# Gate input on VectorE, the second convolution ahead of the last instance's weighted sum, tanh and update one turn later

### Which function is being tuned?

```python
def _effm(x, w_hw, b_hw, gn_w, gn_b, w_b1, b_b1, a_b1, w_b2, b_b2, a_b2, w_cat, b_cat):
    gx = x.reshape(bg, cg, h, w)                       # groups of 32 channels, 32x32 pixels
    hw = concatenate([mean(gx, axis=3), mean(gx, axis=2)])
    hw = einsum('oi,bilk->bolk', w_hw, hw) + b_hw
    x_h, x_w = split(hw)
    gate = gx * sigmoid(x_h) * sigmoid(x_w)
    x1 = (gate - mean(gate)) * rsqrt(var(gate) + EPS) * gn_w + gn_b
    br1 = prelu(conv2d(gx, w_b1, b_b1, padding=1), a_b1) + gx
    br2 = prelu(conv2d(gx, w_b2, b_b2, padding=2, dilation=2), a_b2) + gx
    x2 = einsum('oi,bihw->bohw', w_cat, concatenate([br1, br2])) + b_cat
    x11 = softmax(mean(x1, axis=(2, 3)))
    x21 = softmax(mean(x2, axis=(2, 3)))
    weights = einsum('gc,gchw->ghw', x11, x2) + einsum('gc,gchw->ghw', x21, x1)
    return gx * sigmoid(weights)

x = x + _effm(group_norm(x), ...)    # layer 0
x = x + _effm(group_norm(x), ...)    # layer 1, x is (4, 1024, 32, 32) f32
```

### What does the change do?

The gate's input moves from GpSimd to VectorE, with new waits. The gate's columns move up in GpSimd's turn. TensorE runs all of an instance's convolution parts, and then the weighted sum of the instance before. ScalarE's tanh and final stage and VectorE's kappa and update work on instance n - 2 in turn n, no longer on n - 1. The order of the other stages in the turns of VectorE and ScalarE changes too, and the lists ahead of and behind the loop are adapted.

```diff
             def normalise(n):
                 need(pool, "xnew", n - 4)
+                need(pool, "wsum", n - 3)
...
-            def gate_input(n):
-
-                need(pool, "negm", n)
-                need(pool, "xs", n)
-                g.tensor_scalar(hwin[n.n % 4][:], xs[n.n % 4][:], 1.0 / W, sm("negm", n),
-                                ALU.mult, ALU.add).then_inc(sem("hwin"), 1)
...
             def gate_columns(n):
                 need(pool, "gx", n)
+                need(pool, "pre_c", n - 2)
...
-                       (deviation, 1), (normalise, 1), (half_scale, 1), (gate_input, 0), (gate_columns, 0),
-                       (totals, 0), (gate_input, 1)],
-                      [(gate_mean, 0), (deviation, 2), (half_scale, 2), (gate_rstd, 0), (totals, 1), (normalise, 2),
-                       (low, 2), (gate_columns, 1), (gate_input, 2)],
+                       (deviation, 1), (normalise, 1), (half_scale, 1), (gate_columns, 0), (totals, 0)],
+                      [(gate_mean, 0), (gate_columns, 1), (gate_rstd, 0), (deviation, 2), (half_scale, 2),
+                       (totals, 1), (normalise, 2), (low, 2)],
...
-                      [(slope2, -1), (square_x, 2), (gates, 1), (square_gate, 0), (exponent, -1),
-                       (slope1, 0), (high, 2), (tanh_weights, -1), (final, -1)],
-                      [(slope2, -1), (square_gate, 0), (exponent, -1), (slope1, 0), (tanh_weights, -1),
+                      [(slope2, -1), (tanh_weights, -2), (square_gate, 0), (gates, 1), (exponent, -1), (square_x, 2),
+                       (slope1, 0), (high, 2), (final, -2)],
+                      [(slope2, -1), (tanh_weights, -2), (square_gate, 0), (exponent, -1), (slope1, 0), (final, -2), (tanh_weights, -1),
...
+            def gate_input(n):
+
+                need(dve, "negm", n)
+                need(dve, "rows", n)
+                need(dve, "xs", n)
+                need(dve, "hw", n - 4)
+                v.tensor_scalar(hwin[n.n % 4][:], xs[n.n % 4][:], 1.0 / W, sm("negm", n),
+                                ALU.mult, ALU.add).then_inc(sem("hwin"), 1)
...
-                       (column_sums, 0), (low, 1), (setup_shares, 0), (column_sums, 1), (row_sums, 2),
-                       (setup_consts, 0)],
-                      [(gate_rows, 0), (mean, 2), (prelu2, -1), (branch_sums, -1), (sum_second, -1), (logits, -1),
-                       (variance, 2), (softmax, -1), (sum_gate, -1), (constant_terms, -1), (prelu1, 0),
-                       (column_sums, 2), (kappa, -1), (update, -1), (row_sums, 3)],
-                      [(gate_rows, 0), (prelu2, -1), (branch_sums, -1), (sum_second, -1), (logits, -1),
+                       (column_sums, 0), (gate_input, 0), (low, 1), (setup_shares, 0), (column_sums, 1), (gate_input, 1),
+                       (row_sums, 2), (setup_consts, 0), (row_sums, 3)],
+                      [(prelu2, -1), (branch_sums, -1), (gate_rows, 0), (kappa, -2), (update, -2), (row_sums, 2),
+                       (sum_second, -1), (logits, -1), (mean, 2), (column_sums, 2), (gate_input, 2), (softmax, -1),
+                       (sum_gate, -1), (constant_terms, -1), (prelu1, 0), (variance, 2)],
+                      [(prelu2, -1), (branch_sums, -1), (gate_rows, 0), (kappa, -2), (update, -2), (sum_second, -1), (logits, -1),
...
-                      [(conv(0, 1), 0), (hw_gates, 1), (mean_x, 2), (conv(1, 4), 0), (mean_x2, -1), (conv(4, 5), 0),
-                       (var_x, 2), (conv(5, 6), 0), (weights_gx, -1), (constants, -1), (weights, -1),
-                       (conv(6, 12), 0)],
+                      [(conv(0, 2), 0), (hw_gates, 1), (mean_x2, -1), (conv(2, 5), 0), (mean_x, 2), (conv(5, 10), 0),
+                       (var_x, 2), (conv(10, 12), 0), (weights_gx, -1), (constants, -1), (weights, -1)],
```

### Where does the old version spend its time?

The page is one execution under the profiler, slowest core; times in us unless marked ns, Lnnn a source line. Parts: engine busy times, 40 slices in busy tenths (PEclk is TensorE's granted clock), DMA queues, the critical chain, the costliest instruction groups (busy, mean ns, idle before and its releaser), DMA issues.

```text
span 184.6 us, 3700 instructions; the slowest of 8 cores (172.4 to 184.6 us)
## 1 busy us (share of the span) xinstructions
PE 136.2 (74%) x1372; PEld 66.5 (36%) x1372; DVE 116.3 (63%) x264; ACT 72.9 (40%) x113; POOL 93.9 (51%) x178
## 2 busy tenths in 40 slices
PE   0218199980898669994989398759995959879980
PEld 0218194430443234442434243334342423334530
DVE  1498879182658563875797489565837382574752
ACT  4270200760534333522653274433555212732534
POOL 8553780289138930896089729941895820130000
PEclk9999855798589965798899999985897887999996
DMA  4969999404790298007840874199019760200022
GB/s 141 282 218 205 221 205 214 103 2 94 175 207 0 63 218 195 4 0 179 209 90 0 194 181 100 45 217 206 11 29 211 165 187 0 117 2 0 4 114 114
DMA packets 11842, 22.71 MB, mean 123 GB/s; under 512 B 2224, under 2 KB 4272, under 8 KB 11824
## 3 DMA queue, kind: packets, MB, share of 16 engines
q1 hardware_dynamic: 11632, 21.91, 48.6%
q0 software_dynamic: 192, 0.56, 1.3%
HBM read 2.96 MB, written 2.10 MB: 27 GB/s over the span
## 4 chain that ended last, share of the span: by engine, by line
POOL 38%; PE 36%; DVE 12%; issue 5%; DMA 4%; ACT 2%; SPq 0%; POOLq 0%; DVEq 0%; ACTq 0%
PE zps L906 21%; POOL gate L416 8%; POOL hl L393 7%; POOL hwin L404 5%; POOL gx L381 4%; DMA par<-par_in 4%; PE wps L985 3%; POOL small L374 3%; PE sps L955 3%; POOL small L376 3%; PE sps L929 2%; DVE wsum L826 2%; POOL small L428 2%; PE zps L869 2%; DVE pre L817 1%
## 5 line engine op out<-in xcount | busy, mean ns | idle before, releaser
L906 PE MATMUL zps<-rep,whi 128*32 128x512 f16 (+1 forms) x768 | 73.3, 435 | 0.0
L906 PE MATMUL zps<-rep,wlo 128*32 128x512 f16 (+1 forms) x384 | 42.7, 434 | 0.0
L906 PEld LDWEIGHTS zps<-rep,whi 128*32 128x32 f16 (+1 forms) x768 | 22.1, 104 | 29.8 <-issue 14.8
L533 ACT ACTIVATE slope<-zps,slope_b,par 128x1024 f32<-128x1024 f32 (+1 forms) x17 | 19.6, 1151 | 18.4 <-PE zps L906 18.4
L374 POOL TENSOR_TENSOR small<-small,nums 128x2 f32<-128x2 f32 x8 | 5.6, 704 | 39.5 <-DVE small L734 39.5
L752 DVE SCALAR_TENSOR_TENSOR pre<-zps,bias,slope 128x1024 f32<-128x1024 f32 (+1 forms) x17 | 20.7, 1217 | 5.6 <-ACT slope L533 5.6
L955 PE MATMUL sps<-hwin,par 128*128 128x64 f32 x16 | 5.0, 411 | 24.5 <-POOL hwin L404 24.5
L416 POOL TENSOR_TENSOR gate<-gx,colp 128x1024 f32<-128x1024 f32 x8 | 18.9, 2360 | 0.7
L776 DVE SCALAR_TENSOR_TENSOR gate<-thw,gate 128x1024 f32<-128x1024 f32 x8 | 9.8, 1224 | 11.1 <-POOL gate L416 11.1
L554 ACT ACTIVATE wps<-wps,small,half_tanh 128x1024 f32<-128x1024 f32 x7 | 8.2, 1177 | 20.1 <-DVE small L832 10.2
L985 PE MATMUL wps<-wsum,v_blk 128*128 128x512 f32 x28 | 15.3, 672 | 0.0
(11 more groups left out here) (152 smaller groups left out, 228.3 us busy)
## 6 DMA issues: line engine op xcount, KB each, us to landing
rep<-hl SPq DMA_DIRECT2D x60, 136.0 KB, 2.9
rep<-hl SPq DMA_DIRECT2D x32, 131.8 KB, 2.4
rep<-hl SPq DMA_DIRECT2D x32, 127.5 KB, 3.0
xin<-x_in SPq DMA_DIRECT2D x3, 512.0 KB, 9.6
out<-xin SPq DMA_DIRECT2D x3, 512.0 KB, 3.2
par<-par_in SPq DMA_DIRECT2D x1, 840.0 KB, 7.5
rep<-hl POOLq DMA_DIRECT2D x4, 136.0 KB, 3.9
xin<-x_in SPq DMA_DIRECT2D x2, 256.0 KB, 3.7
```

The costliest lines, as they stand in the source:

```text
L533: a.activation(slope[k][:, at], zps[k][:, at], ACT.Identity, bias=col("slope_b", la, k), scale=vec[f"a_b{k + 1}"][la]).then_inc(sem(f"slop ...
L906: ins = t.matmul(zps[k][g * CG:(g + 1) * CG, half * HALF:(half + 1) * HALF], w[0:used, la, k, d, :], rows, start=(d == 0 and p == 0), stop ...
```

### How long did it take before?

| | before |
|---|---|
| median of 3 | 187.79 us (187.69 to 192.82) |
| profiled execution, its time | 186.77 us |
| its span (core 4, the slowest) | 184.6 us |
| spans of the 8 cores | 172.4 to 184.6 us |
| granted clock of core 4; of cores 3 and 5 (spans 173.1, 172.4) | 0.863; 0.972, 0.971 |
| busy: TensorE / VectorE / GpSimd / ScalarE | 136.2 / 116.3 / 93.9 / 72.9 us |
| chain that ended last | GpSimd 38%, TensorE 36%, VectorE 12%, issue 5%, DMA 4% |
| largest waits on it by group | GpSimd for the variance 39.5 us, TensorE for the gate's input 24.5 us |

### What did the forecast say?

A loop through the gates' tanh was to bound each turn: VectorE's 4.3 us idle plus 13.6 us work, 17.9, plus 0.8 low clock, 18.7 us. Six turns add 1 us; with start and end, about 189 us, range 179 to 197.

### What happened to the run time?

Run time went up by 6.4%.

The changed kernel takes 199.83 us (median of 4 runs, 199.15 to 199.94) against 187.87 us before (median, now of four runs): ratio 1.0636, 95% interval 1.0596 to 1.0677. It is slower by 12 us. One of the runs before, of 192.82 us, was a disturbed one and is left out of the ratio.

A forecast was written before the change was run, and what follows sets the result against it.

The forecast's parts named there:

- within 2%: Whole kernel: a time within 2% of the kernel before, given a chance of 0.38.
- slow case: TensorE's longer pause brings low clock in mean_x2, three convolution parts and mean: about 2 us more per turn, 200 us.
- which loop closes: Logits need the gates' tanh, its square, prelu2 and gate rows, behind slope2, high and the deviation; VectorE idles once per turn.
- VectorE's wait for slope2: VectorE idle once per turn: 0.72 + 0.87 + 1.24 (high) + 1.20 (slope2) plus about 0.3 of handovers, 4.3 us.
- VectorE's own part: VectorE's work per turn: 12.4 plus 0.3 for the gate's input plus about 0.9 of gaps and mean wait, 13.6 us.
- the term for the clock: Low clock stretching TensorE's part of the loop: perhaps 0.8 us a turn, raising 17.9 to 18.7 us.
- slower: Whole kernel: slower than before by over 2%, given a chance of 0.35.
- TensorE no longer waits at the matmul of the gates: Gate's input (1.34 us) and gate columns leave the old loop, so TensorE's 2.93 us wait for that input goes.
- The start: Ahead of the turns: sheds about 1 us on GpSimd.
- the end: Behind the turns: gains an update and a final stage of about 1.3 us each, partly hidden.

### Why was the prediction right or wrong?

The changed kernel took 199.83 us, against 187.87 before: 6.4% slower. The prediction said 189 us, with 179 to 197 as range and "within 2%" as the likeliest case. It missed in size: the measured time is 10.8 us above the forecast and outside the range, which ended short of the 200 us of its own slow case.

**The main cause.** TensorE computes the logits only when ScalarE has done the tanh of the gates of the instance two ahead, since both use one bank. In the changed order that tanh stands behind gate rows on VectorE, kappa, the tanh of the weights and the square of the gate; so a turn is one loop of 21.0 us. TensorE stands still twice in it, for 2.4 to 3.3 and for 2.0 to 2.3 us on the eight cores, and then runs the logits, three convolution parts and the mean, all on the loop, at half its clock. When kappa and the tanh of the gates alone were moved to the front, with the same work on the same engines and the rest of the change in place, the time fell to 175.33 us and the turn to 17.0 us at full clock. With the order left as it was and the two pauses filled with unused matmuls it fell to 189.29 us.

**Right: which loop closes.** The prediction said that the change takes GpSimd's gate stages off one loop and closes another, through high, slope2, prelu2, gate rows, the square and the tanh of the gates, logits, three convolution parts, mean and variance. The chain of waits of the changed kernel runs through these, and GpSimd's share of it fell from 38% to 5%. VectorE's wait for slope2 was put at 4.3 us and measured at 3.52 us: one small operation of GpSimd in it took 0.20 us, not 0.87. The 0.87 was read in a turn of before where the operation ran beside VectorE's weighted sum (128.95 to 130.23 us); in another turn of the same core it took 0.19 us. VectorE's own part, put at 13.6 us, comes out at 14.0 us (18.8 less 3.52 and 1.31, in the kernel with TensorE kept busy).

**Wrong: the term for the clock, and it is the step that failed.** The prediction added "perhaps 0.8" us a turn for low clock on TensorE's part of the loop. With 19 unused matmuls in TensorE's two waits, and nothing else changed, the clock stayed at 1.00 and the turn was 18.8 in place of 21.0 us (in four of five turns; ahead of the first a longer pause was left), the kernel 189.29 in place of 199.83 us. So the term was 2.2 us a turn, and the slow turns are on all cores, whose spans lie within 2.5 us of each other. The prediction had this mechanism as its slow case, with 200 us as its price, but gave "slower" only 0.35. By its own numbers TensorE, with 13.3 us of work at full clock, stood still for 4.6 us of a 17.9 us turn, more than the 3.8 us of 17.1 before, and before, turns with a pause of 2.6 to 2.9 us had run at low clock on six of the eight cores. That the slow case came out at 200 us is luck in part: it held 2.8 us of low clock (0.8 + 2) for six turns and no tanh of the weights, where 2.2 and 1.3 us for five turns were measured.

**Wrong: that TensorE no longer waits at the matmul of the gates.** The gate's input no longer holds it up, but `kappa` does, which VectorE now computes behind gate rows. TensorE waits there for 2.4 to 3.3 us in each turn, where it waited 2.6 to 3.1 us before, and this is the first of the two pauses.

**Wrong: a term left out.** The sum left out the tanh of the weights, and gave no reason for it. It waits for kappa, which VectorE does behind gate rows, and it stands ahead of the square of the gate. It holds up the update by 1.31 us a turn. With it moved behind the tanh of the gates the kernel took 196.97 us; with kappa moved to the head of VectorE's turn 197.15 us. Each gives back 2.7 to 2.9 us, 0.6 to 0.7 a turn.

**How the terms add up.** The forecast was 18.7 us a turn. With the tanh (1.3) and the clock (2.2 in place of 0.8) it is 21.4; less 0.8 at slope2 and with 0.4 more of VectorE's own part it is 21.0, as measured. Before, a turn took 18.6 us on the slowest core, as predicted (18.5). Five turns, not six, ran at this pace between the first logits and the last: 12.2 us. The start, which was to get 1 us shorter, did not (first logits at 51.90 against 51.85 us); the end got 1.0 us longer.

**How far order and clock can be told apart.** At full clock a turn of the kernel before takes 17.0 us (its core 3) and one of the changed kernel 18.8 us (with TensorE kept busy): the order costs 1.8 us. The low clock adds 1.6 us to before's mean turn (18.6) and 2.2 us to the changed one (21.0). So of 2.4 us a turn 1.8 are the longer loop, and 0.6 are low clock that the kernel before didn't already pay. These are turns of different cores and kernels, so the split is an estimate; that clearing the loop undoes both is measured.

**What cost little.** The move of the gate's input to VectorE: with it back on GpSimd and all else as changed the kernel took 197.58 us, about 2 us less and still 5.2% slower than before. Nor is it enough to take TensorE's mean out from behind three convolution parts: with the mean ahead of them the kernel took 198.54 us, since a second path from the logits, through all ten parts and the matmuls that free the buffer of `high`, is only 0.4 us a turn shorter.

### What carries over to other kernels?

Where engines work through fixed lists, write the loop of a turn down with every stage that stands ahead of a needed one in the same list, also those whose data have nothing to do with it; here two such stages (`high`, 1.24 us, and the tanh of the weights, 1.2 us) were part of it. If a new order makes TensorE wait for some us in every turn (here for 2.4 to 3.3 and then 2.0 to 2.3 us), reckon what follows at the low clock, on all cores, as well as at the full one; whether the clock is the cause is tested by unused matmuls in the wait. When one of two paths from the same stage is shortened, price the second first: better move the stage they start from.

### What did the runs show of the hardware that was not expected?

**The same pause gave two speeds.** Before, on core 3, TensorE paused 2.79 to 2.94 us in each turn and kept full clock, 17.0 us a turn; on core 0 it paused 2.62 to 2.93 us and ran two turns on end at a granted 0.75, 20.2 and 20.3 us long. Why one core kept its clock and another did not stays open. With kappa and the gates' tanh first, and waits of 1.51 us at most on core 1 from 90 to 114 us, the clock was 1.00 there. With 4.28 us in one piece (kappa alone moved to the front) it fell. In the changed kernel, with pauses of 2.4 to 3.3 and 2.0 to 2.3 us and 0.4 to 0.7 us of matmul between them, the logits ran at the low clock in each of the middle turns on all eight cores (0.98 us for a group that takes 0.61 us at full clock). The Trainium skill ("TensorE: Matmul & The Clock Gate", Part 1, "What's actually happening") says that the low clock is the default and activity lifts it; the run with unused matmuls agrees, 1.00 in place of 0.82.

**GpSimd's small operations stretch beside VectorE's.** A 128x1 operation on GpSimd (L432) took 0.34 us in a turn of the changed kernel, beside an operation of VectorE with one input. In the kernel with TensorE kept busy it met VectorE's weighted sum of two tensors in SBUF; rows of the timelines of GpSimd and VectorE:

```profile
116.18 1.36 POOL L432 TENSOR_SCALAR small<-small,par 128x1 f32<-128x1 f32 x1
```
```profile
116.04 1.29 DVE L829 SCALAR_TENSOR_TENSOR wsum<-gate,small,pre 128x1024 f32<-128x1024 f32 x1
```

It ended at 117.54 us, just after VectorE's operation (117.33 us). The Trainium skill ("SBUF — State Buffer", "SBUF: two separate sides") says that GpSimd and a VectorE operation with two inputs in SBUF share a port pair that is held for the whole instruction; these rows agree. The 0.87 us of the kernel before, where 0.19 is usual, is such a case too: it ended at 130.28 us, VectorE's weighted sum at 130.23 us. It cost the loop little in the kernel with TensorE kept busy, since that part of GpSimd's list was off it.
